# Second expert stage: three batches sorted by expert, the fourth dense in fp32

**Profile.** The page is one execution under the profiler, slowest core; times in us unless marked ns, Lnnn a source line. Parts: engine busy times, 40 slices in busy tenths (PEclk is TensorE's granted clock), DMA queues, the critical chain, the costliest instruction groups (busy, mean ns, idle before and its releaser), DMA issues.

```text
span 658.4 us, 11490 instructions
## 1 busy us (share of the span) xinstructions
PE 572.4 (87%) x3741; PEld 441.6 (67%) x3741; DVE 405.2 (62%) x948; ACT 223.1 (34%) x443; POOL 256.6 (39%) x292
## 2 busy tenths in 40 slices
PE   8867869999999999905877777777899999999996
PEld 3456858888888888704333333335699899889986
DVE  4685452222222222349686868655688888888887
ACT  2373323333333333312777777535201111111010
POOL 1122956666666666342536300113222222222221
PEclk8755769999999999966899999758899999999999
DMA  9955122222222333143020000000344434444431
GB/s 321 431 214 191 65 64 88 89 86 87 87 87 89 89 88 89 58 142 99 2 67 2 3 3 2 2 17 20 101 139 131 134 130 136 143 143 142 138 131 67
DMA packets 25893, 67.80 MB, mean 103 GB/s; under 512 B 4763, under 2 KB 12475, under 8 KB 25084
## 3 DMA queue, kind: packets, MB, share of 16 engines
q1 hardware_dynamic: 17996, 49.75, 22.1%
q0 software_dynamic: 6048, 16.52, 8.8%
q10 hardware_dynamic: 1808, 0.98, 0.6%
HBM read 56.63 MB, written 10.49 MB: 102 GB/s over the span
## 4 chain that ended last, share of the span: by engine, by line
PE 76%; DVE 10%; ACT 5%; issue 4%; DMA 3%; POOL 2%; SPq 0%; DVEq 0%; ACTq 0%; POOLq 0%
PE psum L1024 15%; PE psum L1052 14%; PE psum L790 10%; PE psum L972 8%; PE psum L965 8%; PE psum L991 4%; PE psum L993 4%; PE psum L1225 4%; PE psum L1193 4%; ACT ex L751 2%; DVE row_max L1660 2%; PE psum L936 1%; POOL cell L418 1%; DVE x L1542 1%; PE psum L838 1%
## 5 line engine op out<-in xcount | busy, mean ns | idle before, releaser
L381 POOL TENSOR_TENSOR w_lo<-w_raw,w_hi 128x512 fp32r<-128x512 f32 x34 | 53.1, 1562 | 136.8 <-ACT w_hi L578 136.8
L1660 DVE TENSOR_REDUCE row_max<-psum 128x4 f32<-128x1024 f32 x64 | 77.7, 1223 | 21.1 <-PE psum L1156 20.9
L410 POOL DMA_INDIRECT ys_scratch<-yb,to_row x63 | 62.2, 987 | 55.2 <-ACT yb L691 53.0
L751 ACT ACTIVATE ex<-psum 128x1024 f32<-128x1024 f32 x64 | 65.6, 1025 | 31.0 <-PE psum L1193 29.4
L1531 DVE COPY actT<-psum 128x256 f32<-128x256 f32 x63 | 26.8, 425 | 79.8 <-PE psum L790 79.8
L578 ACT ACTIVATE w_hi<-w_raw 128x512 fp32r<-128x512 f32 x34 | 21.5, 633 | 154.4 <-PE psum L1052 154.4
L404 POOL DMA_INDIRECT xg<-xs_scratch,from_row x63 | 61.6, 978 | 21.4 <-issue 18.3
L972 PE MATMUL psum<-w_c,xTb 128*128 x252 | 65.4, 382 | 0.0
L965 PE MATMUL psum<-w_e,xTb 128*128 x252 | 57.8, 352 | 0.7 <-ACT xTb L676 0.6
L1612 DVE SCALAR_TENSOR_TENSOR product<-psum,cwB 128x512 f32<-128x512 f32 x64 | 44.3, 692 | 17.3 <-PE psum L1024 12.9
L684 ACT ACTIVATE gated<-psum 128x224 f32<-128x224 f32 x63 | 22.5, 358 | 91.7 <-PE psum L972 91.7
(11 more groups left out here) (214 smaller groups left out, 1149.2 us busy)
## 6 DMA issues: line engine op xcount, KB each, us to landing
cwB<-cw_scratch SPq DMA_DIRECT2D x31, 512.0 KB, 3.9
w_e<-in_we SPq DMA_DIRECT2D x4, 2560.0 KB, 20.8
w_raw<-in_w SPq DMA_DIRECT2D x34, 256.0 KB, 3.8
w_c<-in_wc SPq DMA_DIRECT2D x2, 3072.0 KB, 24.0
yk<-ys_scratch SPq DMA_DIRECT2D x8, 512.0 KB, 4.3
xs_scratch<-xn SPq DMA_DIRECT2D x1, 1024.0 KB, 13.4
out_x<-x SPq DMA_DIRECT2D x4, 256.0 KB, 2.4
xg<-xs_scratch,from_row POOLq DMA_INDIRECT x63, 3.5
```

Source lines behind the costliest of these rows:

```text
L381: pool.tensor_tensor(w_lo[:, slot, :], w_raw[:, slot, :], w_hi[:, slot, :].bitcast(F32), ALU.subtract).then_inc(wlo_done, 1)
L410: pool.indirect_dma_start(ys_d, bass.IndirectOffsetOnAxis(to_row[:, b:b + 1], 0), yb[:, b % YRING], None).then_inc(y_out[b % YRING], 16)
L751: sc.activation(ex[:, step % 3], psum[:, 4:6, :].rearrange("p g (j s) -> p (g j) s", j=2), ACT.Exp, scale=SCORE_SCALE).then_inc(exp_done, 1)
L1660: ve.tensor_reduce(row_max[:, 2 * b + st, 2 * jp:2 * jp + 2, 2 * gp:2 * gp + 2].rearrange("p j g -> p g j"), psum[:, 2 * (pr % 2):2 * (pr ...
```

**Starting point.**

| | us | share |
|---|---|---|
| median of three runs | 668.42 | |
| the profiled execution's own time | 660.21 | |
| its span in the trace | 658.4 | |
| TensorE (PE) busy | 572.4 | 87% |
| TensorE weight loads (PEld), beside PE | 441.6 | 67% |
| VectorE (DVE) busy | 405.2 | 62% |
| ScalarE (ACT) busy | 223.1 | 34% |
| GpSimd (POOL) busy | 256.6 | 39% |
| DMA moved | 67.80 MB | |

**Computes.**

```python
def _route(xf, Wr, br):
    s = jax.nn.sigmoid(xf @ Wr.T + br)
    sg = s.reshape(T, G, E // G)                     # T=1024, G=8 groups, E=32
    group_w = jax.lax.top_k(sg, 2)[0].sum(-1)
    top_g = jax.lax.top_k(group_w, KG)[1]            # KG=4
    gmask = jnp.zeros((T, G), bool).at[jnp.arange(T)[:, None], top_g].set(True)
    masked = jnp.where(gmask[:, :, None], sg, 0.0).reshape(T, E)
    idx = jax.lax.top_k(masked, K)[1]                # K=6
    w = jnp.take_along_axis(s, idx, axis=1)
    w = w / (w.sum(-1, keepdims=True) + 1e-20)
    return (idx, w * SCALE)

idx, w = _route(xf, Wr, br)
gate = jnp.zeros((T, E), w.dtype).at[jnp.arange(T)[:, None], idx].add(w)
def step(acc, ew):
    w1, w2, g = ew                                   # (128, 256), (256, 128), (T,)
    h = jnp.square(jax.nn.relu(xf @ w1.T)) @ w2.T
    return (acc + g[:, None] * h, None)
acc, _ = jax.lax.scan(step, jnp.zeros_like(xf), (W1, W2, gate.T))
shared = jnp.square(jax.nn.relu(hidden_tensor @ Ws1.T)) @ Ws2.T
return shared + moe_out
```

**Modification.** The dense three-pass stage is taken out. Instead:

- During the attention, as soon as a batch of the first three has its result, it is normalized, routed and ranked within each expert, and its rows are scattered to a buffer in device memory that has 768 rows for each expert (GpSimd, one indirect DMA for each of the 6 choices of each of 6 tiles, 36 in all; 29 of them within the attention's steps). That buffer is first filled with finite values, 32 DMAs of 0.75 MB during the first mixture of experts.
- The weights of all 34 chunks are loaded whole during the attention, in 16 pieces.
- Behind the attention: the shared expert on 768 tokens in fp32; 36 small matmuls that give each block's result rows; then 67 blocks of 128 rows, each of one expert. A block is a direct load of its 128 rows, two transposes of 128 columns, two matmuls of 128 columns, a transpose, a matmul of 256 columns, and an indirect DMA that scatters the results.
- The fourth batch (256 tokens) follows behind all blocks, dense in fp32 through all 34 chunks: for each two matmuls of 256 columns up and two of 256 columns down, and two VectorE instructions between them. While that goes on the results of the blocks are read back, weighted and added, four tiles by VectorE and two by GpSimd.

```diff
+NB1 = NB - 1
+NT1 = NB1 * S // P
+CAP = NB1 * S
+NBLK1 = (CAP * TOP1 + E * (P - 1)) // P
+XRING1, YRING1 = 6, 8
+PIECES = 16
+DENSE_FROM = NBLK1 - 2 * 0
...
+        F_STATS, F_APPLY, F_FLIP, F_LOGITS = stages(19, 35, 51), stages(20, 36, 52), stages(21, 37, 53), stages(23, 39, 54)
+        F_EXP, F_SIG, F_GROUPS, F_TOP = stages(24, 40, 55), stages(25, 41, 56), stages(26, 42, 56), stages(27, 43, 57)
+        F_RANK, F_SLOT = stages(29, 45, 58), stages(29, 45, 58)
...
@@ sync engine
+            for e in range(E):
+                if e:
+                    sp.wait_ge(y_ready, 2 * e)
+                part = xs1_d[e * CAP:(e + 1) * CAP + (P if e == E - 1 else 0), :].rearrange("(j p) c -> p j c", p=P)
+                sp.dma_start(part, gamma.unsqueeze(1).broadcast_to([P, part.shape[1], D])).then_inc(xs1_filled, 16)
...
+                sp.dma_start(w1[:, mq * piece:(mq + 1) * piece], w1_d[:, mq * piece:(mq + 1) * piece]).then_inc(w1_in, 16)
...
+            sp.wait_ge(av_step, NSTEP)
+            sp.wait_ge(table1_ready, 1)
+            sp.wait_ge(scattered1, 16 * NT1 * TOP1)
+            for b in range(NBLK1):
+                load_block1(b)
...
@@ GpSimd
+            def scatter1(i):
+                n, k = i // TOP1, i % TOP1
+                if i == 0:
+                    pool.wait_ge(xs1_filled, 16 * E)
+                pool.wait_ge(index1_ready, n // 2 + 1)
+                pool.indirect_dma_start(xs1_d, bass.IndirectOffsetOnAxis(slot_of1[:, n, k:k + 1], 0),
+                                        xn[:, n], None).then_inc(scattered1, 16)
...
@@ TensorE
-                        for k in range(KC):
-                            last = pe.matmul(bank[h], wp[:, slot, D + k * P:D + (k + 1) * P],
-                                             xp[:, k, h * HALF:(h + 1) * HALF], start=(m == 0), stop=(m == 5))
...
+                def up(b, e0):
+                    pe.wait_ge(b1T_saved, b + 1)
+                    if b >= 2:
+                        pe.wait_ge(a1T_saved, b - 1)
+                    for k in range(KC):
+                        last = pe.matmul(bank[HB1[b % 2]][:, 0:P], xTb1[:, b % 2, k],
+                                         w1[:, bass.ds(e0 + SHARED * W1 + D + k * P, P)],
+                                         start=(k == 0), stop=(k == KC - 1))
+                    last.then_inc(up1_ready, 1)
...
+                def down(b, e0):
+                    pe.wait_ge(a1T_saved, b + 1)
+                    if b >= 2:
+                        pe.wait_ge(y1_saved, b - 1)
+                    pe.matmul(bank[YB1[b % 2]][:, 0:D], actT1[:, b % 2], w1[:, bass.ds(e0 + SHARED * W1, D)],
+                              start=True, stop=True).then_inc(y1_ready, 1)
...
+                for b in range(NBLK1):
+                    held[b] = where(b)
+                    up(b, held[b])
+                    if b:
+                        flip_act(b - 1)
+                    if b + 2 < NBLK1:
+                        flip_x(b + 2)
+                    if b >= 2:
+                        down(b - 2, held[b - 2])
...
+            pe.wait_ge(w1_in, 16 * PIECES)
+            shared_up(0)
+            pe.wait_ge(table1_ready, 1)
+            shared_up(1)
+            tray_free()
+            for n in range(NT1):
+                for m in range(n * names // NT1, (n + 1) * names // NT1):
+                    name(m)
+                shared_down(n)
+            blocks1()
+            for u in range(LONE, NC1):
+                dense(u)
+            dense_down(NC1 - 1)
```

More of the change, by code:

```diff
@@ L320, in _ @@
                 load_y(n)
[L322 to L342, removed]
+            piece = NC1 * W1 // PIECES
             for mq in range(4 * NB):
@@ L508, in _ @@
-            add_o(4 * NB - 1)
[L509 to L520, removed]
+                if step in SCATTER_AT:
+                    scatter1(SCATTER_AT[step])
+            add_o(4 * NB - 1)
@@ new lines, in _, with send1, add_y1 @@
+            for i in LATE:
+                scatter1(i)
+            ln_rstd(F_GROUP[NB - 1], (6, 7))
+            def send1(b):
+                pool.wait_ge(y1_saved, b + 1)
+                pool.indirect_dma_start(y1_d, bass.IndirectOffsetOnAxis(to_row[:, b:b + 1], 0),
+                                        y1[:, b % YRING1], None).then_inc(y1_out[b % YRING1], 16)
+            def add_y1(n, order):
+                pool.wait_ge(yk1_in[n // 2], 32)
+                for k in range(TOP1):
+                    y = yk1[:, n, k]
+                    pool.tensor_tensor(y, y, weight_of1[:, n, k:k + 1].broadcast_to([P, D]), ALU.mult).then_inc(pool_chain, 1)
+                adds[0] += TOP1
+                for k in range(TOP1):
+                    pool.wait_ge(pool_chain, 1 + adds[0])
+                    ins = pool.tensor_tensor(x[:, n], yk1[:, n, k], x[:, n], ALU.add)
+                    if k == TOP1 - 1:
+                        ins.then_inc(x_summed, 1)
+                    else:
+                        ins.then_inc(pool_chain, 1)
+                        adds[0] += 1
@@ L523, in _ @@
+            pool.wait_ge(rows1_ready, 1)
+            for b in range(NBLK1):
+                send1(b)
+            pool.wait_ge(sadd_done, 3)
+            pool.wait_ge(weight_ready, 2)
+            for i, n in enumerate((4, 5)):
+                if i:
+                    pool.wait_ge(x_summed, i)
+                add_y1(n, i)
         @block.scalar
@@ new lines, in shared_up @@
+                            at = c * W1 + D + k * P
+                            last = pe.matmul(bank[c], w1[:, at:at + P], xT1[:, k, 0:HALF], start=(k == 0), stop=(k == KC - 1))
+                        last.then_inc(sup_ready, 1)
+                else:
+                    for c in range(SHARED):
+                        for k in range(KC):
+                            at = c * W1 + D + k * P
+                            last = pe.matmul(bank[2][:, c * S:(c + 1) * S], w1[:, at:at + P], xT1[:, k, HALF:CAP],
+                                             start=(k == 0), stop=(k == KC - 1))
+                    last.then_inc(sup_ready, 1)
@@ new lines, in shared_down, with name @@
+            def shared_down(n):
+                to = bank[4 + n // 2][:, n % 2 * D:n % 2 * D + D]
+                pe.wait_ge(sact_done, SHARED if n < 4 else SHARED + 1)
+                for c in range(SHARED):
+                    last = pe.matmul(to, act_s[:, c, n * P:(n + 1) * P], w1[:, c * W1:c * W1 + D],
+                                     start=(c == 0), stop=(c == SHARED - 1))
+                if n % 2:
+                    last.then_inc(sdown_ready, 1)
+            def name(m):
+                pe.wait_ge(onehot1_ready, 2 * (m + 1))
+                pe.matmul(bank[7][:, 0:NBLK1 + 1], lane1[:, m % JRING], cell1[:, m % JRING, 0:NBLK1 + 1],
+                          start=(m == 0), stop=(m == NT1 * TOP1 - 1)).then_inc(onehot1_used, 1)
@@ new lines, in table_experts, with dense_up @@
+            def table_experts():
+                pe.wait_ge(passed_ready, 2)
+                pe.matmul(bank[2][0:E, 0:NBLK1 + 1], ones[0:E, 0:E], passed[:, 0:NBLK1 + 1], start=True, stop=True)
+                pe.matmul(bank[2][0:E, P:P + NBLK1 + 1], filled_b[:, 0:E], passed[:, 0:NBLK1 + 1],
+                          start=True, stop=True).then_inc(experts_ready, 1)
+            def dense_up(u):
+                if 0 < u < LONE:
+                    pe.wait_ge(act3_done, u)
+                elif u >= 2:
+                    pe.wait_ge(act3_done, u - 1)
+                for k in range(KC):
+                    at = u * W1 + D + k * P
+                    last = pe.matmul(dense_bank(u), w1[:, at:at + P], xT1[:, k, CAP:T],
+                                     start=(k == 0), stop=(k == KC - 1))
+                last.then_inc(up3_ready, 1)
@@ new lines, in dense_down, with dense @@
+            def dense_down(u):
+                pe.wait_ge(act3_done, u + 1)
+                for st in range(2):
+                    last = pe.matmul(bank[4][:, st * D:(st + 1) * D], act3[:, u % 2, st * P:(st + 1) * P],
+                                     w1[:, u * W1:u * W1 + D], start=(u == 0 and st == 0), stop=(u == NC1 - 1),
+                                     skip_group_check=True)
+                last.then_inc(down3_done, 1)
+            def dense(u):
+                dense_up(u)
+                if u:
+                    dense_down(u - 1)
@@ new lines, in last_flip, with last_logits @@
+            def last_flip():
+                pe.wait_ge(x1_ready, 2 * NB)
+                for k in range(KC):
+                    for st in range(2):
+                        u = 2 * k + st
+                        flip(bank[2][:, u * P:(u + 1) * P], xn[:, NT1 + st, k * P:(k + 1) * P],
+                             x1T_ready if u == 3 else None)
+            def last_logits():
+                pe.wait_ge(x1T_saved, NB)
+                for i in range(2):
+                    n = NT1 + i
+                    for k in range(KC):
```

(99 more changed lines are left out.)

759 lines of the change are left out of this document (410 added, 349 removed).

**After the run.** The edit cost 1.3% of the run time.

| | before | after |
|---|---|---|
| median, us | 663.23 (12 runs, 661.09 to 672.95) | 674.57 (12 runs, 662.35 to 679.99) |
| profiled execution's own time, us | 660.21 | 675.73 |
| span in the trace, us | 658.4 | 673.9 |
| PE busy | 572.4 | 565.7 |
| DVE busy | 405.2 | 361.0 |

The changed kernel is slower: the ratio to the kernel before is 1.0129, with a 95% interval of 1.0084 to 1.0174. Both kernels spread by over 1% from run to run, so the ratio is taken from undisturbed runs alone and is smaller than that of the medians.

The account below looks back on a forecast made before the run. TensorE was taken to bound the second mixture: 214 us replaced by 180 (20 start, 100 blocks, 57 dense, 3 sums), 34 fewer. With 12 us attention delay and 1 fill, 668.4 - 34 + 13 = 647; predicted 646, between 626 and 672.

Parts of the forecast that it names:

- The price of a block, 1.4 us by its columns: Second mixture: a new block has 896 columns against 1920 in 3.0 us, so about 1.4 us; 1.5 us was put.
- the rival that was named as the strongest: Second mixture: short blocks bound by engine round trips, register loads or DMA, 2.1 us each, end 687 us; slower overall: 0.17.
- The price of a dense chunk, 1.6 to 1.7 us: Fourth batch in the second mixture: 34 chunks of 1024 columns at 1.6 to 1.7 us, 57 us.
- The fill costs perhaps 1 us: First mixture: filling the row buffer with 25 MB was put at perhaps 1 us.
- The attention pays 12 us: Attention: added VectorE routing, rankings and tables and 29 GpSimd scatters were expected to delay it by 12 us.
- some 15 us of small VectorE work: Attention: three routings, rankings and the tables add this work to VectorE, already busy 16.6 of 20 us.
- The start of the stage, 20 us: Behind the attention: shared expert, 36 naming matmuls with one-hots, late scatters and first block loads, about 20 us.
- The blocks, 100 us: Second mixture: 67 blocks at 1.5 us, VectorE's routing and weighting in between included, 100 us in all.
- The dense batch with the additions, 60 us: End of the second mixture: fourth batch's dense chunks 57 us, plus 3 for the read-back and sums.
- hide behind it, save for a few us: Dense fourth batch: read-back and sums of block results run beneath the chunks, leaving 3 us.
- The old stage, 214 us: Second mixture before the change: from the attention's end near 439 us to TensorE's stop about 653 us, all removed.
- The split beside it: Old second mixture: 2.92 us per chunk on 512 tokens, some 193 us for 68, some 20 for start and late routing.

**Why the prediction was wrong.**

The forecast was 646 us, 34 us won in the second mixture and 13 given back before it. Measured were medians of 674.6 us against 663.2, and a ratio of 1.0129, the other way.

The main cause of the outcome: the replaced stage gained 12 us, and the preparation that was put into the two stages ahead of it cost 30, the fill of the row buffer 13 of them and the work inside the attention 17. Between the two traces the attention grew by 16.8 us (123.8 to 140.6), the first mixture by 12.8 us (185.2 to 198.0), and the second mixture with its start and end shrank by 11.7 us (224.1 to 212.4).

The terms of the sum fell short by 12 us for the fill, 5 for the attention, and 25 in the new stage (some 8 at its start, 8 in the blocks and 10 in the dense part). Point by point:

- *The price of a block, 1.4 us by its columns.* Right: 1.37 us a block in steady stretches. So the rival that was named as the strongest, blocks at 2.1 us, didn't happen; the time ended on the other side by other ways.
- *The price of a dense chunk, 1.6 to 1.7 us.* Right: 1.73 us.
- *The fill costs perhaps 1 us.* This is the step that failed outright. The sum gave no reason for it; DMA stood at 30% of its time in that stage, at 86 GB/s. With 25 MB put beside it DMA was busy 64%, at 206 GB/s, far from full, and still the 63 blocks took 12.8 us more. With the fill cut to 4.3 MB alone the stage fell to 184.8 us, its length before the change. The way is a small read: at the head of each block TensorE's queue reads two numbers, the places of the block's expert, from SBUF into registers. While packets of the fill were under way this read took 1.28 us on average (28 reads), otherwise 0.55 (29 reads), and the weight loads that open the block stood idle for 0.72 us ahead of the first kind and 0.03 us ahead of the others; in all 20.6 us instead of 6.9. What in the fill lengthens the read (its 1 KB packets, the one tile that they all come from, the writes to device memory) stays open. The rate alone is not enough: among the second mixture's blocks, where 246 to 261 GB/s moved from 520 to 560 us, the read of one number took 0.30 us in the median and 0.50 at most.
- *The attention pays 12 us.* Right in kind and too small: 16.8 us in the trace, and 17.1 to 23.3 in the four variants that have the same attention. Moving GpSimd's scatters out alone gave 3.3 us back, moving VectorE's routing out as well another 7.6. 5.9 us were left, with the normalization, transposes, logits and weight loads, which the sum had not priced at all. The forecast of some 15 us of small VectorE work was near: in steps 20 to 48 VectorE was busy 52.6 us against 38.7 before, and with the routing moved out 42.4. The stretch grew by 12.3 us (53.2 to 65.6), nearly as much as VectorE's work, though a quarter of its time there had been idle. Between the end of a step's last score matmul and the start of its row maximum, on which the step stands, the 28 steps lost at least 16.7 us in all, against 3.6 before and 6.5 with the routing moved out. The granted clock was lower too: 0.90 in these steps against 1.00 before, and 0.64 against 0.83 from step 48 to the last, where the two windows from 420 to 460 us had 0.68 and 0.58; with the routing moved out the first of these had 0.83. That the waits came first and the lower clock lengthened the steps behind them was argued, not tried by itself. The Trainium skill (TensorE: Matmul & The Clock Gate, "HAM oscillation") says that gaps in which TensorE waits put it back on the lower clock and that the price is paid by the work behind the gap. The stall of the block loads shows the same in small: TensorE waited some 4 us for rows, and the matmul groups right behind took 0.85 us instead of 0.43.
- *The start of the stage, 20 us.* 27.9 us from the first matmul of the shared expert to the first block (465.3 to 493.2). Its first eight matmuls took 5.97 us at half clock, which the attention had left behind; the naming matmuls and the shared expert's way down took 16 us; and 4 us passed with TensorE waiting for VectorE: 0.75 for the last shared sum, 2.7 for the last batch's normalization, which stands ahead of the first block's copy and wasn't in the sum, and the rest for that copy.
- *The blocks, 100 us.* 108 us. While the 67 blocks ran, 4 MB of broadcast weights for the fourth batch were loaded, and one block load took 12.7 us. With the broadcasts issued one at a time the first to last result of the blocks took 96.0 and 99.0 us in two traces, with them together 100.2 to 104.4 us in five, so this term is 1 to 8 us. Another 4 us went in the first 12 blocks, beside which the fourth batch's normalization and routing ran on VectorE: they took 20.4 us, where 12 at the steady pace of 1.37 to 1.38 us make 16.5. That the routing is what held them was not tried.
- *The dense batch with the additions, 60 us.* 69.7 us. The sums "hide behind it, save for a few us" failed: VectorE did six additions in a row, 4.4 and 4.7 us the first two times and 3.1 the other two, between two activations for which TensorE waited. With one addition behind each chunk and nothing else changed the dense part took 59.6 us, which is the term of the sum, and the kernel 660.26 us, a ratio of 1.0018 to the kernel before.
- *The old stage, 214 us.* Taken as a whole from its start to its end, and right. The split beside it was not: 68 pieces of 2.92 us are 199 us, not 193, which leaves 15 us and not 20 for the start. The forecast doesn't hang on it.

With three repairs together (small fill, broadcasts apart, additions apart) the kernel took 649.04 us, ratio 0.9831 (0.9742 to 0.9921). So the idea of the forecast, that the sparse stage is cheaper, holds; three placements that had been priced at next to nothing cost 3.0%, and in its trace the attention took 144.8 us against 123.8 before, 9 us more growth than the 12 of the forecast; that is the largest part of what remains over it.

What stays open: why the first 20 steps of the attention took 38.6 to 38.8 us in four traces with the new attention code and 42.7, 42.7 and 44.5 in three others, of programs that don't differ there. The granted clock in those steps was 0.87 or 0.88 in the first and 0.72, 0.72 and 0.66 in the longer ones. In the one trace of the small fill alone this takes back 6 of the 13 us that its own stage gained, and the kernel as a whole didn't show as shorter (1.0113, between 1.0033 and 1.0194).

**What to carry to other kernels.**

Work moved under another stage is priced by what waits for its engine there, not by the engine's free share: routing put on a VectorE that was idle for a quarter of the attention cost 7.6 us, and a fill put on DMA that was idle for 70% of the first mixture cost 13. Small reads count too: a read of two numbers at the head of each block, hidden before, stood open once the fill ran beside it. A batch of bookkeeping that must share an engine with the critical operation goes in one instruction at a time between its turns; here that alone was worth 10 us of the dense part. And before a buffer is filled whole, ask which rows are ever read: a sixth of the fill was enough for these inputs, and with it the stage had its old length.

**What the runs showed of the hardware that had not been expected.**

TensorE, at full clock and with all its operands in SBUF and PSUM, has 8% of holes while unrelated DMAs write 25 MB to device memory from one SBUF tile: 92.1 to 92.8 us busy in 100 in each trace with the whole fill, 100.0 in each with the small one. The landing time of the gathers it depends on hardly moved (3.6 us against 3.5). What moved is the read of two numbers from SBUF into TensorE's registers: 0.97 to 1.42 us while packets of the fill were under way and 0.53 to 0.78 otherwise, in one and the same trace.

VectorE's addition with two SBUF inputs (128x256 fp32) took 0.72 to 0.86 us while GpSimd did elementwise work (0.54 for the very first) and 0.48 us behind it: six of them in a row 4.41 and 4.74 us, then 3.08 and 3.08. The Trainium skill (GPSIMD Engine Reference, "Specifications") says that GpSimd's SBUF interfaces are shared with VectorE and that VectorE instructions with two SBUF inputs contend; the trace agrees, and VectorE's instructions that read PSUM and one SBUF tile stayed at 0.41 to 0.43 us all along.

The granted clock stays low across the edge of a stage: it was still 0.50 from 460 to 470 us, when the shared expert's matmuls had begun, behind an attention window (440 to 460 us) in which TensorE was busy 17.95 of 20 us at 0.58.
